# The first block of a two-phase layer kernel runs among the loads and splits of its weights

**Profile.** How to read it: one execution, slowest core, us unless ns; L and a number is a source line. 1 busy time by engine, 2 the same in 40 slices (tenths; PEclk the granted TensorE clock), 3 DMA queues, 4 the chain that set the end, 5 groups by cost and what they waited for, 6 DMA issues and landing times. The chain is left out here.

```text
span 4523.8 us, 182121 instructions
## 1 busy us (share of the span) xinstructions
PE 4300.5 (95%) x73868; PEld 3867.9 (86%) x73868; DVE 3486.0 (77%) x7674; ACT 2285.8 (51%) x7515; POOL 1326.0 (29%) x1266
## 2 busy tenths in 40 slices
PE   5999999999999999999999999999999689999998
PEld 4888888888888888888888888888888579999998
DVE  5777777777777777777777777777777588888887
ACT  4444444444445444444444444545444256666665
POOL 1222222222222222222222222222222156666665
PEclk9999999999999999999999999999999789999999
DMA  2010000000001001001011000110110179999997
GB/s 65 33 36 32 32 32 32 32 32 32 32 32 42 32 32 32 32 32 32 32 37 32 32 32 32 32 32 32 38 37 32 71 235 265 269 265 269 269 265 194
DMA packets 195679, 357.32 MB, mean 79 GB/s; under 512 B 17856, under 2 KB 94016, under 8 KB 194992
## 3 DMA queue, kind: packets, MB, share of 16 engines
q1 hardware_dynamic: 161488, 268.55, 17.7%
q0 software_dynamic: 33632, 79.73, 7.8%
HBM read 242.95 MB, written 107.50 MB: 77 GB/s over the span
## 5 line engine op out<-in xcount | busy, mean ns | idle before, releaser
L473 POOL TENSOR_TENSOR rs<-ve,neg_half 128x1 f32<-128x1 f32 x128 | 78.5, 614 | 2537.1 <-DVE ve L1377 2536.9
L618 ACT ACTIVATE PR<-PR,MX 128x64 f32<-128x64 f32 x2048 | 680.6, 337 | 2.0 <-DVE MX L1336 1.7
L802 PE MATMUL bank<-XBh,wsguh 128*128 128x256 f32 x1536 | 442.0, 288 | 1.5 <-DVE WG L1448 1.5
L626 ACT ACTIVATE OTs<-ot_bank 128x256 f32<-128x256 f32 x256 | 98.4, 384 | 677.6 <-PE ot_bank L960 677.4
L1936 PE MATMUL ebank<-XH,WH 128*128 128x256 f32 x1536 | 430.7, 280 | 7.6 <-DVE XL L2018 7.6
L803 PE MATMUL bank<-XBl,wsguh 128*128 128x256 f32 x1536 | 430.8, 280 | 0.0
L804 PE MATMUL bank<-XBh,wsgul 128*128 128x256 f32 x1536 | 430.8, 280 | 0.0
L1936 PE MATMUL ebank<-XH,WL 128*128 128x256 f32 x1536 | 429.6, 280 | 0.0
L1936 PE MATMUL ebank<-XL,WH 128*128 128x256 f32 x1536 | 429.6, 280 | 0.0
L618 ACT ACTIVATION_READ_ACCUMULATOR PR<-PR,MX 128x1 f32 x2048 | 389.6, 190 | 0.0
L2011 DVE TENSOR_TENSOR WL<-WS,WH 128x768 fp32r<-128x768 f32 (+1 forms) x455 | 370.9, 839 | 16.2
(11 more groups left out here) (231 smaller groups left out, 13341.0 us busy)
## 6 DMA issues: line engine op xcount, KB each, us to landing
WS<-in_L_ffn_w_gate_dram SPq DMA_DIRECT2D x65, 768.0 KB
WS<-in_L_ffn_w_up_dram SPq DMA_DIRECT2D x65, 768.0 KB
WS<-in_L_ffn_w_down_dram SPq DMA_DIRECT2D x65, 768.0 KB
norm_rows<-XR SPq DMA_DIRECT2D x64, 576.0 KB, 3.9
X<-in_L_attn_x_dram SPq DMA_DIRECT2D x64, 512.0 KB, 3.6
out_dram<-X SPq DMA_DIRECT2D x64, 512.0 KB, 5.1
CR<-token_counts,count_at POOLq DMA_INDIRECT x136
XG<-norm_rows,row_at POOLq DMA_INDIRECT x132
```

Source lines behind the costliest of these rows:

```text
L473: nc.gpsimd.tensor_tensor(rs2[:, k:k + 1], ve2[:, k:k + 1], neg_half[:, k:k + 1], ALU.pow).then_inc(rstd2_ready.sem, 1)
L618: ins = nc.scalar.activation(PR[b][:, j, :], PR[b][:, j, :], ACT.Exp, bias=MX[b][:, j:j + 1], scale=1.0, accum_out=SU[b][:, j:j + 1])
L626: nc.scalar.activation(OTs[u // 2][:, 2 * (u % 2):2 * (u % 2) + 2, :], ot_bank[:, 0:2 * P].rearrange("p (a b) -> p a b", a=2), ACT.Copy).t ...
L802: nc.tensor.matmul(out, sh, mh, start=first, stop=False)
```

**Starting point.**

| | us |
|---|---|
| median of 3 runs | 4517.09 (4503.93 to 4520.61) |
| profiled execution, own time | 4525.55 |
| its span in the profile | 4523.8 |
| TensorE matmuls busy | 4300.5 (95%) |
| VectorE busy | 3486.0 (77%) |
| ScalarE busy | 2285.8 (51%) |
| GpSimd busy | 1326.0 (29%) |

**Computes.**

```python
x = L0_attn_x
x = x + attn(layernorm(x), Wq, bq, Wk, bk, Wv, bv, Wg1, bg1, Wg2, bg2)
x = x + ffn(layernorm(x), router_w, w_gate, w_up, w_down, ws_gate_up, ws_down)

# attn, 16 heads of 32, chunks of 64
q, k, v = x @ Wq + bq, x @ Wk + bk, x @ Wv + bv
alpha = 0.9 * sigmoid(silu(x @ Wg1 + bg1) @ Wg2 + bg2) + 0.1
intra = softmax(causal(q k^T / sqrt(32))) @ v          # within a chunk
inter_t = q_t @ S;  S = alpha_t * S + k_t v_t^T        # per token
# ffn: softmax router over 64 experts, top 8, at most 256 tokens of an expert
routed = sum over the top 8 of weight * (silu(x w_gate) * (x w_up)) w_down
shared = (silu(sg) * su) @ ws_down,  sg, su = x @ ws_gate_up
```

**Modification.** SyncE no longer waits for GpSimd, and issues its loads in another order, with the three last pieces behind waits for the buffers that they are staged in. The early counts are given by ScalarE (a third of the events) and TensorE (the rest, after the identity is made). GpSimd makes the first block's reciprocal root of the variance right after the identity and the constant -0.5; the other constants follow. The splits stand between the steps of block 0 on ScalarE and VectorE, and TensorE waits for counts of finished splits in the order of `SPLIT`. Some pieces are staged in other buffers. The diff is cut to its core; the definitions that make the helpers are kept.

```diff
+        STAGES = {"wq": (QT[0], QT[1]), "wk": (KT[0], KT[1]), "wv": (V, KTok), "wsgu": (X2, QD, XN), "wsd": (QT[1], KT[1])}
...
+        SMALL_DMAS = 2 * len(COPIES) + 4
+        piece_in = {name: sem(f"{name}_in") for name in piece}
+
+        SPLIT = ["wg1", "rw", "wq0", "wq1", "wg2", "wk0", "wk1", "wv0", "wv1", "wsgu0", "wsgu1", "wsgu2", "wsd0", "wsd1"]
+
+        def split_count(name):
+
+            return SPLIT.index(name) + 1
...
-            sp.wait_ge(begun, 1)
+            def load_piece(name):
+                st, _, _, src = piece[name]
+                sp.dma_start(st, src).then_inc(piece_in[name], 16)
+
             load_x(Turn(0, 0))
-            for (dst, _, _, src), come in zip(staged[:-1], piece_in):
-                sp.dma_start(dst, src).then_inc(come, 16)
+            sp.dma_start(rw, router_w).then_inc(rw_in, 16)
             sp.wait_ge(gate_clear, 1)
             for at in COPIES:
-                sp.dma_start(wg1_f[:, :, at:at + GH], Wg1.rearrange("(c p) n -> p c n", p=P)).then_inc(weights_in, 16)
-                sp.dma_start(wg2_f[at:at + GH, :], Wg2).then_inc(weights_in, 16)
-                sp.dma_start(b1[at:at + GH, :], bg1.rearrange("(p o) -> p o", o=1)).then_inc(weights_in, 16)
-            sp.dma_start(rw, router_w).then_inc(weights_in, 16)
-            for dst, src in ((bq4, bq), (bk4, bk), (b2, bg2)):
-                sp.dma_start(dst[:, :], src.rearrange("(c p) -> p c", p=P)).then_inc(weights_in, 16)
-            sp.dma_start(bvb[:, :], bv.rearrange("(o n) -> o n", o=1).to_broadcast([P, DIM])).then_inc(weights_in, 16)
+                sp.dma_start(wg1_f[:, :, at:at + GH], Wg1.rearrange("(c p) n -> p c n", p=P)).then_inc(wg1_in, 16)
+            load_piece("wq0")
+            for at in COPIES:
+                sp.dma_start(b1[at:at + GH, :], bg1.rearrange("(p o) -> p o", o=1)).then_inc(small_in, 16)
+            load_piece("wq1")
+            for at in COPIES:
+                sp.dma_start(wg2_f[at:at + GH, :], Wg2).then_inc(small_in, 16)
+            for dst, src in ((b2, bg2), (bq4, bq), (bk4, bk)):
+                sp.dma_start(dst[:, :], src.rearrange("(c p) -> p c", p=P)).then_inc(small_in, 16)
+            load_piece("wk0")
+            load_piece("wk1")
+            sp.dma_start(bvb[:, :], bv.rearrange("(o n) -> o n", o=1).to_broadcast([P, DIM])).then_inc(small_in, 16)
+            load_piece("wv0")
+            load_piece("wv1")
+            load_piece("wsgu0")
+            load_piece("wsgu1")
+            sp.wait_ge(xt_filled.sem, Turn(0, 0).value(xt_filled))
+            load_piece("wsgu2")
             load_x(Turn(0, 1))
+            sp.wait_ge(w_low, split_count("wq1"))
+            load_piece("wsd0")
+            sp.wait_ge(w_low, split_count("wk1"))
+            load_piece("wsd1")
...
-            for ev in primed:
-                pool.sem_inc(ev.sem, ev.early)
-            pool.sem_inc(begun, 1)
...
+            pool.sem_inc(ident_made, 1)
+            nc.gpsimd.memset(neg_half[:, :], -0.5).then_inc(half_made, 1)
+            pool.wait_ge(half_made, 1)
+
+            def rstd1(t):
+
+                pool.wait_ge(var1_ready.sem, t.value(var1_ready))
+                nc.gpsimd.tensor_tensor(rs1[:, :], ve1[:, :], neg_half[:, :], ALU.pow).then_inc(rstd1_ready.sem, 1)
+
+            rstd1(Turn(0, 0))
...
-            for i, (piece, high, _, _) in enumerate(staged):
-                if i < len(piece_in):
-                    act.wait_ge(piece_in[i], 16)
-                else:
-                    act.wait_ge(weights_in, 16 * WEIGHT_DMAS)
-                    act.wait_ge(rw_turned, 1)
-                nc.scalar.activation(high, piece, ACT.Copy).then_inc(w_high, 1)
-            nc.scalar.activation(rwT[:, :, 0:E], bank[0][:, 0:KC * E].rearrange("p (a b) -> p a b", a=KC), ACT.Copy).then_inc(rw_ready, 1)
-            nc.scalar.activation(wg2[:, :], wg2_f, ACT.Copy).then_inc(rw_ready, 1)
-            nc.scalar.mul(b1h[:, :], b1[:, :], 0.5).then_inc(rw_ready, 1)
-            nc.scalar.mul(b2h[:, :], b2[:, :], 0.5).then_inc(rw_ready, 1)
-            nc.scalar.mul(bq4s[:, :], bq4[:, :], SCALE).then_inc(rw_ready, 1)
-            act.wait_ge(rw_ready, 5)
+            for ev in primed[0::3]:
+                act.sem_inc(ev.sem, ev.early)
+
+            def piece_high(name):
+
+                st, high, _, _ = piece[name]
+                act.wait_ge(piece_in[name], 16)
+                nc.scalar.activation(high, st, ACT.Copy).then_inc(w_high, 1)
+
+            def gate1_high():
+                act.wait_ge(wg1_in, 16 * len(COPIES))
+                nc.scalar.activation(wg1[0][:, :, :], wg1_f, ACT.Copy).then_inc(w_high, 1)
+
+            def router_high():
+                act.wait_ge(rw_turned, 1)
+                nc.scalar.activation(rwT[:, :, 0:E], bank[0][:, 0:KC * E].rearrange("p (a b) -> p a b", a=KC),
+                                     ACT.Copy).then_inc(w_high, 1)
+
+            def gate2_high():
+
+                act.wait_ge(small_in, 16 * SMALL_DMAS)
+                nc.scalar.activation(wg2[:, :], wg2_f, ACT.Copy).then_inc(w_high, 1)
+                nc.scalar.mul(b1h[:, :], b1[:, :], 0.5).then_inc(biases_scaled, 1)
+                nc.scalar.mul(b2h[:, :], b2[:, :], 0.5).then_inc(biases_scaled, 1)
+                nc.scalar.mul(bq4s[:, :], bq4[:, :], SCALE).then_inc(biases_scaled, 1)
+                act.wait_ge(biases_scaled, 3)
...
-            act.wait_ge(w_low, len(staged) + 2)
...
+            gate1_high()
+            router_high()
             normalise(Turn(0, 0))
+            piece_high("wq0")
             xt_evac(Turn(0, 0), 0)
             xt_evac(Turn(0, 0), 1)
+            piece_high("wq1")
+            gate2_high()
             gate1(Turn(0, 0))
             s1_high(Turn(0, 0))
+            piece_high("wk0")
+            piece_high("wk1")
             q_evac(Turn(0, 0), 0)
             gate2(Turn(0, 0), 0)
             gate2(Turn(0, 0), 1)
             alpha(Turn(0, 0))
+            piece_high("wv0")
+            piece_high("wv1")
             k_evac(Turn(0, 0), 0)
             k_evac(Turn(0, 0), 1)
+            piece_high("wsgu0")
+            piece_high("wsgu1")
+            piece_high("wsgu2")
             q_evac(Turn(0, 0), 1)
+            piece_high("wsd0")
+            piece_high("wsd1")
...
-            pe.wait_ge(consts_made, 1)
+            pe.wait_ge(ident_made, 1)
             pe.wait_ge(consts_done, 1)
-            pe.wait_ge(weights_in, 16 * WEIGHT_DMAS)
+            for ev in primed[1::3] + primed[2::3]:
+                pe.sem_inc(ev.sem, ev.early)
+            pe.wait_ge(rw_in, 16)
             for c in range(KC):
                 last = nc.tensor.transpose(bank[0][:, c * E:(c + 1) * E], rw[:, c * P:(c + 1) * P], ident[0:E, 0:E])
             last.then_inc(rw_turned, 1)
-            pe.wait_ge(rw_ready, 5)
-            pe.wait_ge(w_low, len(staged) + 2)
+
+            def split(name):
+
+                pe.wait_ge(w_low, split_count(name))
...
             xt(Turn(0, 0), 0)
             xt(Turn(0, 0), 1)
+            split("rw")
             gate1(Turn(0, 0))
+            split("wq1")
             project(Turn(0, 0), 0, wq, q_filled, ("Qa", "Qb"))
+            split("wg2")
             gate2(Turn(0, 0), 0)
             gate2(Turn(0, 0), 1)
+            split("wk1")
             project(Turn(0, 0), 0, wk, k_filled, ("Ka", "Kb"), parts=(0,))
             project(Turn(0, 0), 1, wk, k_filled, ("Ka", "Kb"), parts=(0,))
             project(Turn(0, 0), 0, wk, k_filled, ("Ka", "Kb"), parts=(1,))
             project(Turn(0, 0), 1, wk, k_filled, ("Ka", "Kb"), parts=(1,))
             project(Turn(0, 0), 1, wq, q_filled, ("Qa", "Qb"), parts=(0,))
+            split("wv1")
             values(Turn(0, 0), 0, chunks=(0,))
             values(Turn(0, 0), 1, chunks=(0, 1))
             project(Turn(0, 0), 1, wq, q_filled, ("Qa", "Qb"), parts=(1,))
@@ -1126,11 +1188,13 @@
             values(Turn(0, 0), 1, chunks=(2,))
             values(Turn(0, 0), 0, chunks=(3,))
             values(Turn(0, 0), 1, chunks=(3,))
+            pe.wait_ge(consts_made, 1)
             ktok(Turn(0, 0), 0)
             scores(Turn(0, 0), 0)
             ktok(Turn(0, 0), 1)
             state_updates(Turn(0, 0), 0)
             state_updates(Turn(0, 0), 1)
+            split("wsd1")
             xt(Turn(0, 1), 0)
...
-            for i, (piece, high, low, _) in enumerate(staged):
-                if i < len(piece_in):
-                    dve.wait_ge(piece_in[i], 16)
-                dve.wait_ge(w_high, i + 1)
-                v.tensor_tensor(low, piece, high.bitcast(f32), ALU.subtract).then_inc(w_low, 1)
-            dve.wait_ge(weights_in, 16 * WEIGHT_DMAS)
-            dve.wait_ge(rw_ready, 1)
-            v.tensor_tensor(rwT[:, :, E:2 * E], bank[0][:, 0:KC * E].rearrange("p (a b) -> p a b", a=KC),
-                            rwT[:, :, 0:E].bitcast(f32), ALU.subtract).then_inc(w_low, 1)
-            dve.wait_ge(rw_ready, 2)
```

(82 more changed lines are left out.)

**Outcome.** The kernel needs nearly the same time, 0.27% less.

| | before | after |
|---|---|---|
| median, 20 runs each | 4519.48 us | 4505.61 us |
| lowest to highest | 4503.93 to 4527.83 | 4494.97 to 4519.42 |
| ratio of the times | | 0.9973 (95% interval 0.9962 to 0.9984) |
| profiled execution, its span | 4523.8 | 4507.5 |
| TensorE matmuls busy | 4300.5 | 4301.5 |

The change gains 13.9 us between the medians, and the interval of the ratio is 7 to 17 us. That is clear of noise, and about half of the forecast 26 us.

What follows compares the result with a forecast made beforehand. TensorE, busy 95% of the span, was taken to bound the kernel. 29 us earlier less 2.4 gives 26.6, with the rest about 26, less a little for queued loads: 4491 us from 4517, range 4480 to 4504.

Steps and rivals of the forecast that it cites:

- The early start: Opening, where TensorE has no work: the first gate's tanh, at 46.89 us before, would run at about 18 us, 29 us earlier.
- Two low parts ahead of the inverse: VectorE, first block: two splits ahead of the inverse, on which the key transposes wait, would give back about 2.4 us.
- Five more low parts: VectorE, first block: about 5.6 us of splits ahead of the values, where it had idled 4.20 us, leaving 1.4 us.
- After that the work is the same: Behind the opening: work stays unchanged and TensorE's work moves earlier as a block, keeping the gain of about 26 us.

**Why the prediction was wrong.**

The main cause of the outcome is that the first block's chain starts earlier: the gate's tanh runs at 19.62 us instead of 46.89, the first block's output store is issued 21.3 us sooner, and the time falls by 13.9 us between the medians (12 to 16 us at equal granted clock). The forecast was 4491 us, a gain of 26 us; the measured 4505.61 us lies above its range of 4480 to 4504. Two steps failed: the price of the five splits (low parts of weights) that VectorE makes ahead of the first block's values, and the step that nothing changes behind the opening. An event's lead is how much earlier it comes than in the trace of the kernel before. Half clock is the lower of the two levels at which the traces show TensorE's clock, 277 to 308 us of each profiled execution; over 95 runs a microsecond more of it made a run 0.41 us longer, and at equal clock means with that taken out.

- **The early start, forecast 29 us: right, and 1.7 us short.** The load of x is issued at 0.81 us, the tanh stands behind the split that waits for the value bias, as forecast, and is 27.3 us earlier. Of these, 6.4 us are the earlier first load: with the early loads alone, in the old order, the first norm's power ran 6.4 us sooner. But the time of that kernel hardly moved (ratio 0.9997, 0.9982 to 1.0012; 2.0 us less at equal clock). The rest comes from not waiting for all weights and splits.
- **Two low parts ahead of the inverse (the reciprocals of the decays), forecast to cost 2.4 us: right.** The lead is 27.6 us when the decays start (54.40 to 26.83 us) and 25.3 us when the inverse does (57.85 to 32.56).
- **Five more low parts, forecast to cost 1.4 us or less since VectorE had been idle there: wrong, this term was mis-sized.** It cost 4.35 us at the first store. The prediction looked at VectorE's own queue, where the values could wait. The five splits stand beside GpSimd's two products, which take 1.98 and 2.19 us there instead of 1.21 and 1.22, and two of the splits are slowed too, to 2.24 and 2.23 us from 1.23. GpSimd then waits another 3.08 us for the last split, on a line of the change that the prediction passed over. The lead falls from 25.3 to 20.5 us at GpSimd's next step, the fold, and TensorE's key transposes wait 8.2 us for GpSimd (2.5 before). With the five low parts nearly left out the first store came at 121.80 us instead of 126.15. With the wait alone moved behind the fold it came at 127.46 us, of which 1.4 us are more time at half clock: the fold's steps then ran beside the splits, at 1.22, 1.76 and 1.76 us instead of 0.24, 1.05 and 1.05.
- **"After that the work is the same": wrong for the time.** From the first block's store to the last block's the traces compare as follows. The evened time is the stretch less 0.41 of its half-clock time; idle is the stretch less TensorE's busy time.

| kernel (one trace each; us) | first to last block's store | at half clock | evened | TensorE idle |
|---|---|---|---|---|
| before | 3446.9 | 215.0 | 3358.7 | 112.9 |
| before, loads at once | 3441.6 | 201.4 | 3359.1 | 112.7 |
| after, five low parts left out | 3442.7 | 208.2 | 3357.3 | 112.1 |
| after | 3452.3 | 218.4 | 3362.8 | 116.3 |
| after, once more | 3448.6 | 208.2 | 3363.2 | 115.7 |
| after, GpSimd's wait behind the fold | 3440.4 | 187.7 | 3363.4 | 116.0 |
| after, loads held 18.6 us | 3440.0 | 184.3 | 3364.4 | 116.2 |
| after, loads held 93.1 us | 3453.2 | 215.0 | 3365.0 | 117.3 |

The idle time is read from lines like these two, of before and of after (length of the stretch, then TensorE's busy time):

```profile
147.45:3594.31 3446.86, 3333.98 (x65908) 2963.02 (x65907) 2627.01 (x5995) 1638.96 (x6233) 705.29 (x621) 0.97 0.10 33
...
126.15:3578.49 3452.34, 3336.06 (x65908) 2964.48 (x65907) 2627.44 (x5995) 1637.23 (x6233) 705.47 (x621) 0.97 0.10 33
```

All five traces with the five low parts in the first block take 4 to 6 us more here than the trace of before, and TensorE idles 3 to 4 us more in them. The three traces without these splits in the first block's way do not. So about 4 us are lost behind the opening, and they go with the five low parts. In the two traces of after about 2 us of the extra idle time are waits that the profile lays to no other engine (82.4 us before, 84.6 and 84.3 after), and the wait that grows most among the others is TensorE's for VectorE's sum of the attention weights, in the last blocks: 3.6 to 3.9 us in the five traces, 1.7 or 1.8 in the three. Why work in block 0 has this effect so much later was not tried and stays open, and so does whether the zeros of the kernel without low parts play a part.

Two explanations of the loss fell. It is not idle time paid back by the clock: with all loads held by 93.1 us the kernel took 93 to 97 us more. And it is not only the clock that the runs drew, since 12 to 16 us is what remains with the clock evened out.

The sum as measured is 27.3 at the tanh, less 2.0 to the inverse, less 4.8 to the fold, plus 0.8 to the first store (not followed further): 21.3 us. With 3.4 us more at half clock than before up to there, this is 22.7 us at equal clock. Less 4.1 us in the blocks behind it, 18.6 us are left at the last block's store. The two traced executions as wholes are 19.5 us apart at equal clock, and the series 12 to 16. What is missing is in good part luck of the one trace of before: brought to 300 us of half clock that execution took 4526.1 us, 5 to 6 us above the mean of its kernel (4520.4 and 4520.9), while the traces of after (4506.6 and 4506.5) lie within 2.3 us of the means of theirs (4508.9 and 4505.0). Where that execution was slow is not known, so each lead read from it may be a few microseconds too large.

The Trainium skill, page "GPSIMD Engine Reference", section "Specifications", says that GpSimd shares its interfaces to the on-chip memory with VectorE, and that the two contend when a VectorE instruction has two inputs there. The trace agrees: each split reads two inputs from that memory, and beside the splits 1.21 us became 1.98 us with no change in GpSimd's product itself. The view of that one product in the kernel after shows it across all blocks (duration in ns, min/median/max):

```profile
L520 POOL TENSOR_TENSOR RI<-PV,AL x64: 1204/1211/1975, 36.3 to 3500.4; 128x512 f32<-128x512 f32 x64
```

One of 64 took 1975 ns, the first, beside the splits; in the trace of before the slowest of the 64 took 1227 ns.

**What to carry to other kernels.**

Work that is moved into another engine's idle time must be priced on both engines that share a path: five splits that VectorE had room for cost 4.35 us through GpSimd, whose elementwise products took up to 1.8 times as long beside them, and moving an explicit wait there only moved the cost. Follow one event of each block through both traces and see where the lead shrinks, before an end-to-end time is believed; with runs that spread by 25 us, compare at equal granted clock, and first see whether the traced execution is itself typical: the one of before was 5 to 6 us slow. Time a kernel in the same series as what it is compared with, since two series of one kernel differed by 3.9 us at equal clock. For a small gain, hold the start back by a known time once: it tells what a microsecond there is worth at the end (here 1.0, for a hold of 93.1 us).

**What the runs showed of the hardware that was not expected.**

- VectorE's two-input subtract and GpSimd's two-input multiply slow each other: 1.23 to 2.24 us for the first, 1.21 to 1.98 us for the second, and 0.24 to 1.22 us for a small GpSimd step of 16 elements a partition, which loses a whole microsecond beside a long VectorE instruction. In the trace of after, VectorE's first three splits for the shared expert end at 37.17, 39.33 and 41.48 us and GpSimd's two products at 38.25 and 40.39 us: the ends alternate, some 1.1 us apart, as they would if the two engines took turns, one instruction each.
- A microsecond at half clock costs 0.41 us of this kernel (95 runs), and runs of one kernel differ by up to some 70 us in it (mean clocks of 0.964 to 0.972 in one series, over 4500 us).
- The `sem_inc` instructions of GpSimd in the old opening (some 70) cost time that no line shows: the engine's first clear stands at 6.83 us in the trace of before and at 0.81 us after the increments went to ScalarE and TensorE, also in the kernel where only they and the start of the loads were changed.
